# Token layers run batch by batch, with the steps of one batch spread over four jobs

## The edit

The two layers of four batches become eight jobs (layer, batch). Each engine's program runs twelve steps; a step handles five jobs at once: the queries, values and keys of job `now`; the turned keys, context, turned queries and outputs of the job before it (`last`); the first feed-forward product and Gelu of the one before that (`second`); the second product of the third; the last layer norm's turn and the head of the fourth (layer 1 only). Within a step, queries come first and keys last. Buffers that were laid out over all batches are laid out by batch, the layer norm's scratch gets columns of its own for the token layers, and the turns of the layer norms are numbered in the new order (`LN_TURN`). h is normalised batch by batch inside the steps, into z instead of y, and the next block's first turns alternate with its products. The arithmetic and the number of products stay; the bodies of the moved functions are those of the loops before. GpSimd's constants stay behind its last layer norm, which is now that of h.

```diff
+JOBS = L * B
+LN_TURN = {(0, b): b + 1 for b in range(B)}
+for step in range(1, JOBS + 4):
+    for back, n in ((3, 2), (4, 0), (1, 1)):
+        l, b = divmod(step - back, B)
+        if 0 <= step - back < JOBS and (n or l == L - 1):
+            LN_TURN[2 * l + n if n else 5, b] = len(LN_TURN) + 1
...
-        expkT = big[:, 0:4096].rearrange("p (c t) -> p c t", c=NC4)
+        expkT = big[:, 0:4096].rearrange("p (b c t) -> p b c t", b=B, c=NC4)
...
-        gmat = big[:, 0:2048].rearrange("p (b c d) -> p b c d", b=B, c=NC4)
+        gmat = expkT.rearrange("p b c t -> p b (c t)")[:, :, 0:NC4 * D].rearrange("p b (c d) -> p b c d", c=NC4)
...
-        hid_v = q_v.rearrange("p t c -> p (t c)").rearrange("p (c t) -> p c t", c=NC4)
+        hid_v = q_v.rearrange("p t c -> p (t c)").rearrange("p (b c t) -> p b c t", b=B, c=NC4)
...
-        st = sb("st", [128, TT, 6])
-        mv = sb("mv", [128, TT, 2])
-        ve = sb("ve", [128, TT])
-        rstd = sb("rstd", [128, TT])
-        mhalf = sb("mhalf", [128, TT])
+        st = sb("st", [128, TT + VT, 6])
+        mv = sb("mv", [128, TT + VT, 2])
+        ve = sb("ve", [128, TT + VT])
+        rstd = sb("rstd", [128, TT + VT])
+        mhalf = sb("mhalf", [128, TT + VT])
...
+        def jobs_at(step, *backs):
+
+            return [divmod(step - back, B) if 0 <= step - back < JOBS else None for back in backs]
...
+            def token_keys(l, b):
+                for p in range(2):
+                    ps = claim(("k", l, b, p), "dve", "act")
...
+            def turn_keys(l, b):
+                pe.wait_ge(act_evac, free_at[("k", l, b, 1)])
+                for i in range(2):
+                    ps = claim(("kt", l, 2 * b + i), "act")
...
+            def token_context(l, b):
+                pe.wait_ge(act_evac, free_at[("kt", l, 2 * b + 1)])
+                pe.wait_ge(act_evac, free_at[("v", l, 2 * b + 1)])
+                ps = claim(("ctx", l, b), "dve")
...
+            def second_tokens(l, b):
+                pe.wait_ge(act_evac, free_at[("f1", l, b, 1)])
+                ps = claim(("f2", l, b), "dve")
...
+            for step in range(JOBS + 4):
+                now, last, second, third, fourth = jobs_at(step, 0, 1, 2, 3, 4)
+                if now:
+                    turn_tokens(2 * now[0], now[1])
+                if last:
+                    token_values(last[0], 2 * last[1] + 1)
+                if third:
+                    second_tokens(*third)
+                if last:
+                    turn_keys(*last)
+                if now:
+                    token_queries(now[0], 2 * now[1])
+                if fourth and fourth[0] == L - 1:
+                    turn_tokens(2 * L, fourth[1])
+                if now:
+                    token_values(now[0], 2 * now[1])
+                if last:
+                    token_context(*last)
+                if second:
+                    turn_tokens(2 * second[0] + 1, second[1])
+                if now:
+                    token_queries(now[0], 2 * now[1] + 1)
+                if fourth and fourth[0] == L - 1:
+                    token_heads(fourth[1])
+                if last:
+                    turn_queries(*last)
+                if second:
+                    hidden_tokens(*second, 0)
+                if last:
+                    context_weights(*last)
+                if second:
+                    hidden_tokens(*second, 1)
+                if now:
+                    token_keys(*now)
+                if last:
+                    token_outputs(*last)
...
-            turn96(5)
...
-            qkv96(5, wqkv96[0])
+            turn_first(0)
+            for b in range(B):
+                if b < B - 1:
+                    turn_first(b + 1)
+                qkv96(5, wqkv96[0], [b])
...
+            for step in range(JOBS + 4):
+                now, last, second, third, fourth = jobs_at(step, 0, 1, 2, 3, 4)
+                if now:
+                    l, b = now
+                    gain_shift(2 * l, b, V_G1 + l, V_B1 + l)
+                if last:
+                    l, b = last
+                    keep_values(l, 2 * b + 1)
+                    keep_turned_keys(l, b)
+                if fourth and fourth[0] == L - 1:
+                    gain_shift(2 * L, fourth[1], V_GF, V_BF)
+                if now:
+                    l, b = now
+                    keep_values(l, 2 * b)
+                if second:
+                    l, b = second
+                    gain_shift(2 * l + 1, b, V_G2 + l, V_B2 + l)
+                if last:
+                    keep_turned_queries(*last)
+                if now:
+                    l, b = now
+                    token_queries(l, 2 * b)
+                    token_queries(l, 2 * b + 1)
+                if second:
+                    hidden_tokens(*second)
+                if now:
+                    token_keys(*now)
...
-            evac96(5)
-            queries(5, HD ** -0.5)
+            evac96(5, batches=[0])
+            for b in range(B):
+                if b < B - 1:
+                    evac96(5, batches=[b + 1])
+                queries(5, HD ** -0.5, [b])
...
+            def token_heads(b):
                 for i in range(NT):
                     n = min(CP, NI - CP * i)
                     ps = take(("h", b, i))
                     dve.tensor_tensor(h[0:n, NT * b + i, :], ps[0:n, 0:C], row[0:n, R_HEAD:R_HEAD + C],
                                       ALU.add).then_inc(dve_evac, 1)
-            
+                dve.wait_ge(dve_evac, free_at[("h", b, NT - 1)])
+                ln_stats(h, range(NT * b, NT * b + NT), CP)
+
+            for step in range(JOBS + 4):
+                now, last, second, third, fourth = jobs_at(step, 0, 1, 2, 3, 4)
+                if third:
+                    l, b = third
+                    add_to_x(("f2", l, b), b, R_FF2 + D * l)
+                if now:
+                    l, b = now
+                    exponents_of_queries(l, 2 * b)
+                if last:
+                    keep_context(*last)
+                if now:
+                    l, b = now
+                    exponents_of_queries(l, 2 * b + 1)
+                if fourth and fourth[0] == L - 1:
+                    if fourth[1] == 0:
+                        dve.wait_ge(ld_head, 16 * (1 + B))
+                        for s in range(2):
+                            for p in range(2):
+                                dve.wait_ge(st_y[s][p], 16)
+                    token_heads(fourth[1])
+                if last:
+                    keep_context_weights(*last)
+                if third:
+                    l, b = third
+                    ln_apply_at(LN_TURN[2 * l + 2, b], x, y_v, pair(b), 128, TT)
+                if now:
+                    largest_keys(*now)
+                    l, b = now
+                    finish_q(l, 2 * b)
+                if fourth and fourth[0] == L - 1:
+                    b = fourth[1]
+                    ln_apply_at(LN_TURN[5, b], h, z, range(NT * b, NT * b + NT), CP)
+                if last:
+                    l, b = last
+                    add_to_x(("o", l, b), b, R_OUT + D * l)
+                if now:
+                    l, b = now
+                    finish_q(l, 2 * b + 1)
+                if last:
+                    l, b = last
+                    ln_apply_at(LN_TURN[2 * l + 1, b], x, y_v, pair(b), 128, TT)
...
-            normalise(5, h, y96)
...
-            for n in range(2 * L + 1):
-                if n == 1:
-                    pool.memset(ctxT, 0.0).then_inc(ctx_zeroed, 1)
-                for b in range(B):
-                    power(B * n + b, range(2 * b, 2 * b + 2), 128)
-            
+            for b in range(B):
+                power(b, range(TT + 2 * b, TT + 2 * b + 2), 128)
+            pool.memset(ctxT, 0.0).then_inc(ctx_zeroed, 1)
+            for step in range(1, JOBS + 4):
+                last, third, fourth = jobs_at(step, 1, 3, 4)
+                if third:
+                    l, b = third
+                    power(LN_TURN[2 * l + 2, b] - 1, range(TT + 2 * b, TT + 2 * b + 2), 128)
+                if fourth and fourth[0] == L - 1:
+                    b = fourth[1]
+                    power(LN_TURN[5, b] - 1, range(NT * b, NT * b + NT), CP)
+                if last:
+                    l, b = last
+                    power(LN_TURN[2 * l + 1, b] - 1, range(TT + 2 * b, TT + 2 * b + 2), 128)
 
...
-            for b in range(B):
-                power(B * 5 + b, range(NT * b, NT * b + NT), CP)
...
```

More of the change, by code:

```diff
@@ new lines, in turn_tokens @@
+            def turn_tokens(n, b):
+                pe.wait_ge(ln_y, LN_TURN[n, b])
+                ps = claim(("yT", n, b), "act")
+                for i in range(2):
+                    mm = pe.transpose(ps[:, 128 * i:128 * i + 128], y_v[:, 2 * b + i, :], ident[:, :])
+                done(mm, "act")
+            def token_keys(l, b):
+                for p in range(2):
+                    ps = claim(("k", l, b, p), "dve", "act")
```

(208 more changed lines are left out.)

79 lines of the change are left out of this document (1 added, 78 removed).

## The computation

```python
x = einsum(patches, conv_w) + conv_b               # 4 batches x 256 tokens x 128
for i in range(2):
    y = ln(x)                                       # layer norm, gain, shift
    q, k, v = heads(y @ qkv_w[i])                   # 8 heads of 64
    q = softmax(q, axis=-1) * scale                 # over the 64 features of a head
    k = softmax(k, axis=-2)                         # over the 256 tokens
    ctx = einsum('bhnd,bhne->bhde', k, v)
    x = x + merge(einsum('bhnd,bhde->bhne', q, ctx)) @ out_w[i] + out_b[i]
    x = x + gelu(ln(x) @ ff1_w[i] + ff1_b[i]) @ ff2_w[i] + ff2_b[i]
h = concat(ln(x) @ head_w + head_b, txt)            # 4 batches x 288 rows x 192
# next block: layer norm of h, then its queries, keys and values
```

## Where the time went without the edit

| | |
|---|---|
| median of 3 runs | 1015.14 us (1014.59 to 1017.35) |
| the profiled execution, its own time | 1015.7 us |
| its span in the trace | 1013.8 us |
| TensorE matmul busy | 933.2 us (92%), 7346 instructions |
| VectorE busy | 525.4 us (52%) |
| ScalarE busy | 424.9 us (42%) |
| GpSimd busy | 258.5 us (25%) |
| mean granted TensorE clock | 0.946 of full speed |

### Its profile

How to read it: one execution, slowest core, us unless ns; L and a number is a source line. 1 busy time by engine, 2 the same in 40 slices (tenths; PEclk the granted TensorE clock), 3 DMA queues, 4 the chain that set the end, 5 groups by cost and what they waited for, 6 DMA issues and landing times.

```text
span 1013.8 us, 21092 instructions
## 1 busy us (share of the span) xinstructions
PE 933.2 (92%) x7346; PEld 744.0 (73%) x7347; DVE 525.4 (52%) x1676; ACT 424.9 (42%) x1148; POOL 258.5 (25%) x392
## 2 busy tenths in 40 slices
PE   7699799869999999999799999987999998988996
PEld 3359668747888888888576666574899985775996
DVE  0386576584444644546426666567344337466333
ACT  0253464422554454545116666520445542431552
POOL 1100100151332332322023333210454422012431
PEclk9898998979999999999989999986999999988998
DMA  9800000020000000000000000039111119033113
GB/s 351 274 1 1 1 0 1 1 95 0 2 2 2 2 2 2 2 2 2 2 1 1 2 1 2 2 79 281 39 46 43 41 49 225 10 120 130 43 40 86
DMA packets 28060, 50.27 MB, mean 50 GB/s; under 512 B 4476, under 2 KB 21804, under 8 KB 27084
## 3 DMA queue, kind: packets, MB, share of 16 engines
q1 hardware_dynamic: 23756, 40.55, 13.6%
q0 software_dynamic: 4224, 8.66, 2.7%
HBM read 41.13 MB, written 8.06 MB: 49 GB/s over the span
## 4 chain that ended last, share of the span: by engine, by line
PE 81%; DVE 14%; issue 2%; ACT 1%; DMA 1%; POOL 0%; ACTq 0%; DVEq 0%; SPq 0%; POOLq 0%
PE bank L599 12%; PE bank L851 9%; PE bank L608 7%; PE bank L682 6%; PE bank L814 6%; PE bank L617 4%; PE bank L692 3%; PE bank L567 3%; PE bank L824 3%; PE bank L424 3%; PE bank L708 2%; PE bank L415 2%; DVE st L1231 2%; PE bank L458 2%; PE bank L484 2%
## 5 line engine op out<-in xcount | busy, mean ns | idle before, releaser
L599 PE MATMUL bank<-low,qg 96*120 96x288 f32 x464 | 133.4, 410 | 0.5 <-DVE low L1352 0.5
L1819 POOL TENSOR_TENSOR rstd<-ve,mhalf 96x3 f32<-96x3 f32 (+1 forms) x44 | 35.2, 800 | 303.4 <-DVE ve L1237 303.4
L1855 POOL TENSOR_TENSOR qg<-low,wlT 96x240 f32<-96x240 f32 x116 | 68.8, 595 | 161.3 <-PE bank L599 143.7
L1397 DVE TENSOR_REDUCE nm<-bank 120x1 f32<-120x288 f32 x116 | 53.1, 458 | 109.7 <-PE bank L599 108.2
L1065 ACT ACTIVATE pt<-bank,nm 120x288 f32<-120x288 f32 x116 | 58.1, 501 | 108.4 <-DVE nm L1397 107.9
L608 PEld LDWEIGHTS bank<-wms,pt 121*96 121x96 f32 x696 | 84.9, 162 | 16.6 <-issue 0.6
L608 PE MATMUL bank<-wms,pt 121*96 121x120 f32 x696 | 90.1, 265 | 0.4 <-ACT big L1076 0.4
L599 PEld LDWEIGHTS bank<-low,qg 96*120 96x120 f32 x464 | 76.6, 183 | 18.0 <-issue 2.1
L851 PE MATMUL bank<-low,big 128*128 x504 | 87.7, 329 | 0.9 <-ACT big L1151 0.9
L851 PEld LDWEIGHTS bank<-low,big 128*128 128x128 f32 x504 | 81.6, 189 | 4.4 <-issue 4.4
L682 PE MATMUL bank<-low,qg 96*126 96x288 f32 x224 | 75.8, 421 | 0.9 <-DVE low L1352 0.9
(11 more groups left out here) (246 smaller groups left out, 1702.6 us busy)
## 6 DMA issues: line engine op xcount, KB each, us to landing
low<-in_ew SPq DMA_DIRECT2D x16, 579.0 KB, 7.3
big<-in_patches SPq DMA_DIRECT2D x7, 1024.0 KB, 13.2
big<-in_ew SPq DMA_DIRECT2D x4, 1152.0 KB, 13.5
big<-in_ew SPq DMA_DIRECT2D x4, 768.0 KB, 20.4
tokens<-y SPq DMA_DIRECT2D x3, 864.0 KB, 17.9
z<-results SPq DMA_DIRECT2D x8, 216.0 KB, 4.0
low<-in_qkv_w SPq DMA_DIRECT2D x2, 768.0 KB, 10.8
big<-in_ew SPq DMA_DIRECT2D x4, 384.0 KB, 11.8
```

Of the source, the lines that this page charges most:

```text
L599: mm = pe.matmul(bank[v % 3][0:MR, 0:N], qg[v % 4][0:r, k, :], kT[0:r, k, N * b:N * b + N], start=(k == 0), stop=(k == CK - 1))
L1397: dve.tensor_reduce(nm[v % 4][0:MR, :], bank[v % 3][0:MR, 0:N], AX.X, ALU.max, negate=True)\
L1855: pool.tensor_tensor(qg[u][0:CP, :, :].rearrange("p k (h n) -> p k h n", h=H), qT[0:CP, :, n0:n0 + RT].unsqueeze(2).to_broadcast([CP, CK, ...
```

## Expected

Three nearly level in-order engines were taken to set the steps; 128 us work, 5 filling, 12 stalls, 9 draining and 8 before the turn of h make 162 against 173.7, about 11 gained: 1004 us, range 995 to 1015.

## Measured

New time over old: 0.9749, so faster.

The change takes the kernel from 1014.92 us to 990.41 us (medians of four runs each; 986.67 to 992.51 after), a ratio of 0.9749 with a 95% interval of 0.9716 to 0.9783.

What follows compares the result with a forecast made beforehand.

Steps and rivals of the forecast that it cites:

- TensorE's work, 128 us, 15.5 us a job: Layers and head: TensorE's products at full speed were estimated at 128 us, 15.5 us per job.
- Stalls of 12 us in the full steps: Full steps: with three in-order engines nearly level, steps of 17 to 17.5 us, not 15.5; 12 us of stalls.
- The price of the table loads: ScalarE alternates Exp and Gelu within a step: two table loads of 1283 ns each, about 13 us of work per job.
- Filling and draining, 14 us together: Layers and head: about 5 us filling the pipeline, 9 us draining the last four jobs, with two layer norms in series.
- The wait ahead of the turn of h, 8 us for GpSimd's constants: Before the turn of h: 8 us, since GpSimd's constants, the longest 2.0 us, now follow h's last layer norm.
- The time before, 173.7 us: Kernel before: 173.7 us from TensorE's first turn of tokens at 45.73 us to its first turn of h at 219.41.
- The 17.8 us of waits for normalised tokens: Kernel before, within the 173.7 us: TensorE waiting for the normalised tokens alone, part of about 46 us waiting or lower-clock products.
- The way to be slower: Table loads and VectorE's order make each step wait on the previous one: 20 us steps, about 1025 us; slower 0.11.

## Looking back

### Why the forecast had the direction right and the size wrong

The forecast was 11 us of gain (1004 us); 24.5 were measured (990.41). It summed TensorE's products at full speed, losses while the pipeline fills and drains, stalls in the full steps, and a wait for GpSimd's constants, and compared that with the time before between the first turn of tokens and the first turn of h.

**The main cause.** Batches took turns at each kind of work before, so that TensorE waited for VectorE's layer norms and softmax and then ran its next products at a lower clock. The change spreads the steps of a batch over overlapping jobs, which gives TensorE other work in those waits. From the first turn of tokens to the end of the head the same 832 products went from 168.96 to 143.61 us: 10.7 us less idle time, and 14.7 us less busy time at a granted clock of 0.96 instead of 0.89. That the lower clock costs time by itself was shown on the kernel before: with three spare products in each of its four 2.8 us waits, which compute nothing sooner, it fell from 1015.16 to 1005.06 us, and the turns and products right behind those waits took 6.3 us less. The rest of the 14.7 us is put down to the clock by the granted clocks alone.

**TensorE's work, 128 us, 15.5 us a job: right.** A full step measured 15.33 us; eight of them, and 1.4 us for the last turn and the head of each of the four batches, make 128.3 us.

**Stalls of 12 us in the full steps: wrong, and this is the step that failed.** The forecast had three in-order engines nearly level, with steps of 17 to 17.5 us. In the six steps from 65.58 to 155.75 us TensorE had no stall at all, and each step that handled a job at every stage of the layers took 15.33 us. VectorE needed 13.0 us a step, not 14 to 15, and ScalarE 11.4, not 13; more important, their work for a job is wanted only some products later. ScalarE's exponentials of the keys end at 96.31 us, and TensorE turns them at 97.31; VectorE's normalised tokens, ready at 99.04, are turned at 101.69:

```profile
96.10 0.21 ACT L1085 ACTIVATION_READ_ACCUMULATOR big<-bank,nkmax 128x1 f32 x1
```

```profile
98.44 0.60 DVE L1337 TENSOR_SCALAR y<-low,mv,rstd 128x128 f32<-128x128 f32 x2
```

Such margins take up small delays whole. With two more reductions of VectorE in each step, so that it was busy for 93% of it, the step stayed at 15.33 us; with Exp in place of Gelu, so without the table loads, it stayed at 15.33; with one more product of 0.86 us on TensorE it grew by 0.86. TensorE alone sets these steps.

**The price of the table loads.** The forecast's 1283 ns for a load was right, and two came in each step, but nothing waited for them. The Trainium skill, "ScalarE: Activation LUTs", section "What ACT_TABLE_LOAD costs", adds a drain of about 1380 ns to each switch, 2.66 us in all. The trace does not agree for these switches: an activation ends at 105.52 us, the load starts at 105.54 and the next activation at 106.83, so a switch cost 1.3 us. By that page's figure, as an estimate, two switches would have added 2.8 us to ScalarE's step, more than its margin of 1.0 us ahead of the turned keys, and the full steps would have had stalls.

**Filling and draining, 14 us together: nearly right.** The layers and the head took 143.61 us; less 128.3 that leaves 15.3. Of these 8.8 are idle time. Most of the rest is put down to products at the lower clock: the granted clock was 0.84 in the two steps that fill the pipeline and 0.94 in the four that drain it, with 1.00 between. How the 15.3 us divide into filling and draining, forecast at 5 and 9, was not measured.

**The wait ahead of the turn of h, 8 us for GpSimd's constants: right in size.** TensorE waited 7.58 us, where it had waited 6.84 before. GpSimd's timeline, and the end of that wait on TensorE's:

```profile
189.66 0.84 POOL L1926 TENSOR_TENSOR rstd<-ve,mhalf 96x3 f32<-96x3 f32 x1 [5.32 <-DVE ve L1327]
190.46 2.01 POOL L1945 MEMSET low<- 96x2304 f32 x1
...
195.13 0.13 POOL L1953 IOTA iota<- 96x8 f32 x1
```

```profile
195.32 2.15 PE L609 MATMUL bank<-ident,z 96*96 96x96 f32 x12 [7.58 <-POOL iota L1953]
```

The constants, which need nothing of h, stand behind GpSimd's power for the layer norm of its last batch. That power ends at 190.50 us, so some 2.8 us of the wait are still the last layer norm, and 4.8 are the constants.

**The time before, 173.7 us: 2.1 us too small.** It was counted from 45.73 us, where the chain of waits passes to TensorE. Its timeline has the first turn at 43.61 us. A chain's row gives the moment at which an engine begins to decide the end, not the moment at which it begins to work. The 17.8 us of waits for normalised tokens that the forecast put inside its 173.7 us are read too high as well: 6.7 of them, 5.29 and 1.44, end at 45.73 us or before. The forecast's sum didn't use them.

With the measured terms the sum closes: 128.3 of work, 15.3 of filling and draining, 0 of stalls and 7.6 of waiting make 151.2 us against 175.8 before, 24.6 us less; the first turn comes 0.5 us later than before, and the turn of h 24.1 us sooner.

**The way to be slower: real, but not here.** The forecast named steps that wait on each other, 20 us long, at 1025 us. Such steps come when the first feed-forward product stands in the step of its outputs: with that alone put back, steps were 23.29 us and the kernel took 1051.61 us. What protects the change, with VectorE's order as it is, is the lag of one step, not the order of queries and keys: with the keys moved ahead of the queries steps were 15.58 us, and the kernel took 990.32 us.

### What to carry to other kernels

When a pipeline runs over in-order engines, compare each engine's busy time in a step, and then, for each result that another engine wants, the work that engine has in between: if both leave room, as here, the slowest engine sets the step and small extra work on the others is free. Keep each dependent stage a step behind where a layer norm or softmax lies between. Price TensorE's waits with the products behind them, since these can run slower too: here TensorE's busy time fell by more (14.7 us) than its idle time (10.7).

### What the runs showed of the hardware

A wait of TensorE can cost more than its length. Behind a wait of 2.8 us for the layer norm the next 32 products of 256 columns took 8.49 us; with the wait filled by products they took 7.07. The granted clock was 0.89 over the layers with the waits, and 1.00 in the 90 us without any; the two levels are 1.2 and 2.4 GHz. Not every wait did so: behind one of 1.45 us in the draining steps the head's six instructions took 1.28 us, as they did without a wait. The Trainium skill, "TensorE: Matmul & The Clock Gate", section "Part 1: The HAM clock gate", calls the throttled state the default, which activity releases; the filled waits agree: the kernel took 1005.06 us instead of 1015.16 with added products whose results nobody reads.
